# Two fused attention and graph layers on one core: a second buffer for the transposed probabilities, TensorE's `attend` moved, and a wait of GpSimd taken out

## The chip, the cores and the metric

The kernel runs on one core of one Trainium2 chip. The metric is device time in microseconds (us) of that core. All times below are of this kernel before the change.

## The reference

The input is `x` (64, 256, 512), a batch of 64 graphs of 256 nodes with 512 features, and one adjacency matrix `adj` (256, 256) of zeros and ones. Two layers follow each other. Cut to what matters:

```python
# layer 0
mi = x @ Wi.T;  mj = x @ Wj.T                       # Wi, Wj: the halves of W (512, 1024)
deg = a.sum(axis=1)                                  # a = adj as float
h = layernorm(x + deg[None, :, None] * (mi + b) + einsum('ij,bjo->bio', a, mj))
# layer 1: 8 heads of 64
q, k, v = h @ Wq.T + bq, h @ Wk.T + bk, h @ Wv.T + bv
scores = where(adj == 0, -inf, q k^T / 8)
o = softmax(scores) @ v                              # heads side by side again
out = layernorm(h + o @ Wo.T + bo)
```

Everything is in 32-bit floats. The layer norms have no scale or shift.

## The kernel before, in words

The weights stay in SBUF for the whole run. Each is split into a high part, rounded to the matmul's format, and a low part, the rest; so is each activation, and a product is three matmuls: high by high, low by high, high by low. ScalarE makes the high parts (`copy_hi`, lines 569 to 604, `pt_high` line 624), VectorE subtracts them to get the low parts (`low`, `pt_low` line 791); for `x` transposed both are made by GpSimd (`xT_high` line 236, `split_xT` line 252).

The batch elements are taken one by one. A step (`step(b, ...)`, one on each engine) does the attention of element `b`, layer 0 and the projections of element `n = b + 1`, and the output projection `y` of element `b - 1`. There are 64 elements: step 0 stands alone and has no `y`, a hardware loop of 30 passes has two steps each (1 to 60), then come steps 61 and 62, and a last step for element 63. GpSimd's two instructions for `x` transposed, which serve element `b + 2`, are in steps 0 to 61. The order on each engine is written out by hand in its `step`; engines wait for each other by semaphores. All matmuls of TensorE are thus in one fixed queue.

The heads go in pairs, "groups" g = 0 to 3. For each group: `scores` writes the two heads' scores for two groups at a time (`pair`) into the four PSUM banks `attn[0..3]`; VectorE adds the mask and takes the maxima (`maxima`); ScalarE takes the exponentials in place in `probs`; the sums are inverted on VectorE; ScalarE normalises the even head, GpSimd the odd one; `transpose_p` transposes them back into `attn`; `pt_high` and `pt_low` copy them to SBUF as `pT_hi` and `pT_lo`; `attend` multiplies by `v` into the bank `av`; `o_low_part` copies half of the partitions of `av` to `o_part` (ScalarE) and `o_sum` adds the bias and gives `oT` (VectorE); `o_high` and `split_o` split it for `y`.

`pT_hi` and `pT_lo` have room for one group, so `pt_high(b, g, 0)` waits for `av_done` of group g - 1. `av` and `o_part` have room for one group too: `attend(b, g)` waits for `av_read` of group g - 1, which `o_sum` gives. `scores(b, 1)` waits until both `pT_lo` of group 1 are made, since it overwrites the banks that they are read from.

Layer 0 in a step: `mj`, `mi`, `aggregate` on TensorE, the sums into `h` on VectorE, its mean and variance (`norm_stats`, `norm_mean`), on GpSimd `root("h", n)`, line 270, which writes `rstd_h` by a power of -0.5, and on VectorE `norm_apply("h", n, h_row)`, line 843, one instruction for each of two rows of `h` (128x512 each). TensorE's `transpose_h` waits for both. `y_sum(b - 1, 0)`, line 823, adds the first half of `y` to `hb` on VectorE, and the second half of `transpose_h` waits for it.

After `root("h", n)` GpSimd waits for both rows of `norm_apply` (line 309), then does `xT_high(b + 2)` and `split_xT(b + 2)`. In the prologue, for element 1, `xT_high(1)` follows `root("h", 0)` without that wait. SyncE issues the loads and stores; the load of `x` transposed for the next element waits for `xT_split`.

Of the kernel before, what the change touches and what calls it, by code (L numbers as in the profile page):

```python
# [24 lines left out]
F32 = mybir.dt.float32  # L25
# [6 lines left out]
P = 128  # L32
# [7 lines left out]
def build(nc, x, xT, adj, adjT, w0T, b0, wqT, wkT, wvT, woT, bq, bk, bv, bo, out):  # L40
# [16 lines left out]
    with ExitStack() as ctx:  # L57
        def sb(name, shape, dt=F32):
            return ctx.enter_context(nc.sbuf_tensor(name, shape, dt))
# [41 lines left out]
        k_lo = sb("k_lo", [P, C, N], F32R)  # L101
        v_both = sb("v_both", [P, R, HEADS, 2 * DH], F32R)
        probs = sb("probs", [P, 2, 2, R, N])
        pT_hi = sb("pT_hi", [P, 2, R, N], F32R)
        pT_lo = sb("pT_lo", [P, 2, R, N], F32R)
        o_part = sb("o_part", [HALF, 2, N])
        oT = sb("oT", [P, N])
        oT_hi = sb("oT_hi", [P, G, N], F32R)
# [126 lines left out]
        def _(pool):  # L235
# [67 lines left out]
            def step(b, parity, y_=True, ahead=True):  # L303
                n = b + 1
                add_bias(n)
                normalise_odd(b, 0)
                normalise_odd(b, 1)
                root("h", n)
                if ahead: pool.wait_ge(normed["h"], R * (n + 1))
                if ahead: xT_high(b + 2)  # L310
                if ahead: split_xT(b + 2)
                split_o(b, 0)
                split_o(b, 1)
                normalise_odd(b, 2)
                normalise_odd(b, 3)
                if y_: root("out", b - 1)
                split_o(b, 2)
                residual(n, 1 - parity, stored=y_)
                split_o(b, 3)
# [17 lines left out]
        def _(pe):  # L337
            def mm(dst, lhsT, rhs, start, stop):
                return pe.matmul(dst, lhsT, rhs, start=start, stop=stop)  # L339
# [133 lines left out]
            def transpose_p(b, g, i):  # L473
                pe.wait_ge((norm_even_done, norm_odd_done)[i], G * b + g + 1)
                dst = attn[2 * (g % 2) + i][:, :].rearrange("p (k q) -> p k q", k=R)
                for kt in range(R):
                    for r in range(R):
                        last = pe.transpose(dst[:, kt, r * P:(r + 1) * P],  # L478
                                            probs[:, g % 2, i, r, kt * P:(kt + 1) * P], ident[:, :])
                last.then_inc(pt_done, 1)  # L480

            def attend(b, g, first=False):

                if g == 0:
                    pe.wait_ge(read["v"], R * (b + 1))
                pe.wait_ge(pt_read, 2 * (G * b + g) + 2)
                if not (first and g == 0):
                    pe.wait_ge(av_read, G * b + g)
                for i in range(2):
                    terms = [(kt, half) for kt in range(R) for half in (pT_hi, pT_lo)]  # L490
                    for j, (kt, half) in enumerate(terms):
                        last = mm(av[:, i * N:(i + 1) * N], v_both[:, kt, 2 * g + i, :], half[:, i, kt, :],
                                  j == 0, j == len(terms) - 1)
                last.then_inc(av_done, 1)

            def step(b, parity, y_=True, ahead=True):
                n = b + 1
                mj(n, 0)
                scores(b, 0, not y_)
                mj(n, 1)  # L500
                mi(n, 0)
                mi(n, 1)
                aggregate(n, 0)
                aggregate(n, 1)
                transpose_p(b, 0, 0)
                transpose_p(b, 0, 1)
                if y_: y(b - 1, 0)
                transpose_p(b, 1, 0)
                transpose_p(b, 1, 1)
                attend(b, 0, not y_)  # L510
                if y_: y(b - 1, 1)
                transpose_h(n, 0)
                transpose_h(n, 1)
                scores(b, 1)
                attend(b, 1)
                q(n, 0)
                q(n, 1)
                k(n, 0)
                k(n, 1)
                transpose_p(b, 2, 0)  # L520
                transpose_p(b, 2, 1)
                v(n, 0)
                attend(b, 2)
                transpose_p(b, 3, 0)
                transpose_p(b, 3, 1)
                v(n, 1)
                attend(b, 3)

# [39 lines left out]
        def _(act):  # L568
# [54 lines left out]

            def pt_high(b, g, i, first=False):
                act.wait_ge(pt_done, 2 * (G * b + g) + i + 1)
                if i == 0 and not (first and g == 0):
                    act.wait_ge(av_done, G * b + g)
                nc.scalar.copy(pT_hi[:, i, :, :],  # L628
                               attn[2 * (g % 2) + i][:, :].rearrange("p (k q) -> p k q",
                                                                     k=R)).then_inc(pt_hi_done, 1)  # L630

# [13 lines left out]
            def step(b, parity, y_=True, ahead=True):  # L645
                n = b + 1
                mj_high(n, 0)
                exponentials(b, 0)
                mj_high(n, 1)
                exponentials(b, 1)  # L650
                normalise_even(b, 0)
                normalise_even(b, 1)
                pt_high(b, 0, 0, not y_)
                pt_high(b, 0, 1, not y_)
                pt_high(b, 1, 0, not y_)
                pt_high(b, 1, 1, not y_)
                o_low_part(b, 0, not y_)
                hT_high(n, 0)
                hT_high(n, 1)
                o_low_part(b, 1)  # L660
                o_high(b, 0, not y_)
                exponentials(b, 2)
                o_high(b, 1)
                q_high(n, 0)
                exponentials(b, 3)
                normalise_even(b, 2)
                q_high(n, 1)
                k_high(n, 0)
                normalise_even(b, 3)
                k_high(n, 1)  # L670
                pt_high(b, 2, 0)
                pt_high(b, 2, 1)
                o_low_part(b, 2)
                pt_high(b, 3, 0)
                pt_high(b, 3, 1)
                o_high(b, 2)
                o_low_part(b, 3)
                v_high(n, 0)
                v_high(n, 1)
                o_high(b, 3)  # L680
# [51 lines left out]
        def _(dve):  # L732
# [57 lines left out]

            def pt_low(b, g, i):
                dve.wait_ge(pt_hi_done, 2 * (G * b + g) + i + 1)
                V.tensor_tensor(pT_lo[:, i, :, :],  # L793
                                attn[2 * (g % 2) + i][:, :].rearrange("p (k q) -> p k q", k=R),
                                pT_hi[:, i, :, :].bitcast(F32), ALU.subtract).then_inc(pt_read, 1)

            def o_sum(b, g, first=False):

# [50 lines left out]
            def step(b, parity, y_=True, ahead=True):  # L849
                n, other = b + 1, 1 - parity  # L850
                mj_low(n, 0)
                maxima(b, 0, not y_)
                maxima(b, 1, not y_)
                mj_low(n, 1)
                inverse_sums(b, 0)
                mi_sum(n, 0)
                inverse_sums(b, 1)
                mi_sum(n, 1)
                agg_sum(n, 0)
                agg_sum(n, 1)  # L860
                norm_stats("h", n, 0, read["agg"], h_row)
                norm_stats("h", n, 1, read["agg"], h_row)
                norm_mean("h", n)
                pt_low(b, 0, 0)
                pt_low(b, 0, 1)
                norm_apply("h", n, h_row)
                pt_low(b, 1, 0)
                pt_low(b, 1, 1)
                if y_: y_sum(b - 1, 0, other)
                o_sum(b, 0, not y_)  # L870
                if y_: y_sum(b - 1, 1, other)
                hT_low(n, 0)
                hT_low(n, 1)
                maxima(b, 2)
                o_sum(b, 1)
                maxima(b, 3)
                q_low(n, 0)
                if y_: norm_stats("out", b - 1, 0, read["y"], hb_row[other])
                inverse_sums(b, 2)
                if y_: norm_stats("out", b - 1, 1, read["y"], hb_row[other])  # L880
                if y_: norm_mean("out", b - 1)
                inverse_sums(b, 3)
                q_low(n, 1)
                if y_: norm_apply("out", b - 1, hb_row[other])
                k_low_half(n, 0)
                k_low_half(n, 1)
                pt_low(b, 2, 0)
                pt_low(b, 2, 1)
                o_sum(b, 2)
                pt_low(b, 3, 0)  # L890
                pt_low(b, 3, 1)
                o_sum(b, 3)
                v_low(n, 0)
                v_low(n, 1)
# [110 lines left out]
```

## Time and profile before

| | us |
|---|---|
| median of 3 runs | 3103.67 |
| lowest, highest | 3101.49, 3103.95 |
| the profiled execution | 3101.49 |
| its span, first to last instruction | 3099.7 |
| busy in it: TensorE matmuls | 3047.3 (98%) |
| VectorE | 2035.2 (66%) |
| ScalarE | 1660.3 (54%) |
| GpSimd | 1157.2 (37%) |
| mean granted clock of TensorE | 0.993 of full speed |

Times in the rows are microseconds from the start of the span, unless marked ns. PE is TensorE, DVE VectorE, ACT ScalarE, POOL GpSimd. L846 is line 846 of the kernel. The end of a matmul is modelled and lies behind the start of the next one, so starts are what tells how matmuls follow each other. "Idle before" an instruction is the time from the end of the one before it on its engine, and the arrow names what released it. `hT_hi` and `hT_lo` share their memory with `mj_hi` and `mj_lo` and stand under those names; `wo` is the weight of `y`, `wq` of `q`; the name `attn<-k_hi,q_hi` is a matmul of `scores`, `attn<-ident,probs` of `transpose_p`, `proj<-ident,h` of `transpose_h`, `av<-pT_hi,v_both` of `attend`.

### The profile page before, as it was taken

The page shows a single profiled execution, that of the slowest core. Times are in us where ns is not written, and L with a number is a line of the kernel's source. Part 1 is how long each engine was busy: PE and PEld are TensorE (multiplying, and loading weights), DVE is VectorE, ACT ScalarE, POOL GpSimd, SP SyncE. Part 2 cuts the span into 40 slices and gives each one's busy share as a digit, 9 for nine tenths or more (in the row PEclk, how much of TensorE's full clock was granted, in tenths as well). Part 3 has the DMA queues.
Part 4 walks back from the last instruction along what each step waited for, and adds up shares of the span by engine and source line. Part 5 has one row for each costly group of instructions (what it writes and reads, how often), then busy time and mean ns, then how long its engine had stood idle before and what let it go on. Part 6 is the DMA issues. An engine that isn't in the chain of part 4 may idle for free.

```text
span 3099.7 us, 59624 instructions
## 1 busy us (share of the span) xinstructions
PE 3047.3 (98%) x20480; PEld 2688.8 (87%) x20480; DVE 2035.2 (66%) x5644; ACT 1660.3 (54%) x4487; POOL 1157.2 (37%) x1097
## 2 busy tenths in 40 slices
PE   6999999999999999999999999999999999999996
PEld 5888888888888888888888888888888888888885
DVE  5666666666666666666666666666666666666665
ACT  3555555555555555555555555555555555555554
POOL 3333343333333333433333334334333333343332
PEclk8999999999999999999999999999999999999998
DMA  3101101011011011010110110110101101101000
GB/s 129 35 21 41 40 20 41 24 37 41 20 41 41 20 41 38 23 41 20 41 41 20 41 41 20 41 31 30 41 20 41 41 20 41 41 20 41 27 28 21
DMA packets 73002, 108.36 MB, mean 35 GB/s; under 512 B 3600, under 2 KB 36880, under 8 KB 72976
## 3 DMA queue, kind: packets, MB, share of 16 engines
q1 hardware_dynamic: 72976, 108.02, 10.6%
q8 instruction: 15, 0.25, 0.0%
q14 instruction: 11, 0.09, 0.0%
HBM read 74.46 MB, written 33.55 MB: 35 GB/s over the span
## 4 chain that ended last, share of the span: by engine, by line
PE 97%; DVE 1%; DMA 0%; ACT 0%; issue 0%; POOL 0%; SPq 0%; POOLq 0%; DVEq 0%; ACTq 0%
PE proj L339 73%; PE av L339 8%; PE attn L478 7%; PE attn L466 7%; PE proj L416 2%; DMA hb<-in_w0T 0%; DMA xb<-in_x 0%; ACT probs L612 0%; DVE h L846 0%; DVE pT_lo L793 0%; POOL xb L259 0%; DVE probs L778 0%; DVE wi_lo L898 0%; POOL var_eps_h L273 0%; DVE h L821 0%
## 5 line engine op out<-in xcount | busy, mean ns | idle before, releaser
L612 ACT ACTIVATE probs<-probs,exp_bias 128x256 f32<-128x256 f32 x1024 | 508.8, 499 | 180.3 <-DVE exp_bias L784 180.3
L281 POOL TENSOR_TENSOR oT_lo<-oT,oT_hi 128x256 fp32r<-128x256 f32 x256 | 189.3, 739 | 1040.8 <-ACT oT_hi L643 1040.8
L628 ACT CAST pT_hi<-attn 128x512 fp32r<-128x512 f32 x512 | 275.5, 591 | 457.9 <-PE av L339 253.6
L803 DVE SCALAR_TENSOR_TENSOR oT<-av,bv_cols,o_part 64x256 f32<-64x256 f32 x512 | 243.3, 475 | 379.4 <-ACT o_part L636 291.7
L248 POOL TENSOR_TENSOR probs<-probs,row_inv 128x512 f32<-128x512 f32 x256 | 263.7, 1040 | 454.1 <-DVE row_inv L789 454.1
L793 DVE TENSOR_TENSOR pT_lo<-attn,pT_hi 128x512 fp32r<-128x512 f32 x512 | 327.3, 681 | 120.5 <-ACT pT_hi L628 118.5
L636 ACT COPY o_part<-av 64x512 f32<-64x512 f32 x256 | 149.3, 583 | 479.9 <-PE av L339 478.3
L778 DVE CUSTOM_DVE_ANT_0 probs<-attn,mask_add 128x256 f32<-128x256 f32 x1024 | 372.0, 420 | 13.4 <-issue 3.3
L339 PE MATMUL proj<-mj_hi,wq_hi 128*128 128x256 f32 x1024 | 289.0, 282 | 1.5 <-DVE mj_lo L738 1.5
L339 PE MATMUL proj<-mj_hi,wq_lo 128*128 128x256 f32 x1024 | 288.9, 282 | 0.0
L339 PE MATMUL proj<-mj_lo,wq_hi 128*128 128x256 f32 x1024 | 288.7, 282 | 0.0
L339 PE MATMUL proj<-mj_hi,wk_hi 128*128 128x256 f32 x1024 | 287.9, 281 | 0.0
L339 PE MATMUL proj<-mj_hi,wk_lo 128*128 128x256 f32 x1024 | 287.9, 281 | 0.0
L339 PE MATMUL proj<-mj_lo,wk_hi 128*128 128x256 f32 x1024 | 287.9, 281 | 0.0
L339 PE MATMUL av<-pT_hi,v_both 128*128 128x256 f32 x1024 | 269.3, 296 | 8.2 <-DVE pT_lo L793 4.7
L478 PE MATMUL attn<-ident,probs 128*128 128x128 f32 x2048 | 267.5, 274 | 9.4 <-ACT probs L621 5.4
L478 PEld LDWEIGHTS attn<-ident,probs 128*128 128x128 f32 x2048 | 235.9, 141 | 27.1 <-ACT probs L621 6.1
L339 PE MATMUL av<-pT_lo,v_both 128*128 128x256 f32 x1024 | 257.5, 284 | 0.0
L621 ACT ACTIVATE probs<-probs,row_inv 128x256 f32<-128x256 f32 x512 | 230.9, 501 | 11.8 <-DVE row_inv L789 11.7
L738 DVE TENSOR_TENSOR mj_lo<-proj,mj_hi 128x512 fp32r<-128x512 f32 x256 | 170.4, 686 | 88.8 <-ACT mj_hi L571 88.7
L571 ACT CAST mj_hi<-proj 128x512 fp32r<-128x512 f32 x256 | 142.6, 583 | 158.5 <-PE proj L416 102.0
L815 DVE SCALAR_TENSOR_TENSOR h<-proj,deg,xb 128x512 f32<-128x512 f32 x128 | 96.1, 751 | 197.9 <-PE proj L339 195.5
(98 smaller groups left out, 8633.0 us busy)
## 6 DMA issues: line engine op xcount, KB each, us to landing
xT_raw<-in_xT SPq DMA_DIRECT2D x64, 512.0 KB, 4.6
xb<-in_x SPq DMA_DIRECT2D x64, 512.0 KB, 5.3
out<-hb SPq DMA_DIRECT2D x64, 512.0 KB, 3.3
probs<-in_w0T SPq DMA_DIRECT2D x1, 1024.0 KB, 6.8
hb<-in_w0T SPq DMA_DIRECT2D x1, 1024.0 KB, 8.9
probs<-in_wqT SPq DMA_DIRECT2D x1, 1024.0 KB, 5.1
hb<-in_wkT SPq DMA_DIRECT2D x1, 1024.0 KB, 5.9
probs<-in_wvT SPq DMA_DIRECT2D x1, 1024.0 KB, 5.2
```

The source lines that it names most:

```text
L248: pool.tensor_tensor(probs[:, g % 2, 1, :, :], probs[:, g % 2, 1, :, :], row_inv[:, g % 2, R:2 * R].unsqueeze(2).to_broadcast([P, R, N]), ...
L281: pool.tensor_tensor(oT_lo[:, g, :], oT[:, :], oT_hi[:, g, :].bitcast(F32), ALU.subtract).then_inc(o_split, 1)
L339: return pe.matmul(dst, lhsT, rhs, start=start, stop=stop)
L466: last = pe.matmul(attn[2 * (g % 2) + i][:, r * N:(r + 1) * N], q_[home, g, r * P:(r + 1) * P], k_[home, g, :], start=(r == 0 and j == 0), ...
L478: last = pe.transpose(dst[:, kt, r * P:(r + 1) * P], probs[:, g % 2, i, r, kt * P:(kt + 1) * P], ident[:, :])
L612: last = nc.scalar.activation(e, e, ACT.Exp, bias=exp_bias[:, g % 2, s:s + 1], scale=SCALE, accum_out=row_sum[:, g % 2, s:s + 1])
L621: last = nc.scalar.activation(e, e, ACT.Copy, scale=row_inv[:, g % 2, r:r + 1])
L628: nc.scalar.copy(pT_hi[:, i, :, :], attn[2 * (g % 2) + i][:, :].rearrange("p (k q) -> p k q", k=R)).then_inc(pt_hi_done, 1)
L738: V.tensor_tensor(dst, src, high.bitcast(F32), ALU.subtract).then_inc(read[kind], 1)
L778: last = V.tensor_tensor_reduce(out=probs[:, g % 2, i, r, :], in0=attn[2 * (g % 2) + i][:, r * N:(r + 1) * N], in1=mask_add[:, r, :], scal ...
L793: V.tensor_tensor(pT_lo[:, i, :, :], attn[2 * (g % 2) + i][:, :].rearrange("p (k q) -> p k q", k=R), pT_hi[:, i, :, :].bitcast(F32), ALU.s ...
L803: last = V.scalar_tensor_tensor(out=oT[i * HALF:(i + 1) * HALF, :], in0=av[0:HALF, i * N:(i + 1) * N], scalar=bv_cols[:, 2 * g + i:2 * g + ...
```

## The change

`pT_hi` and `pT_lo` get a second buffer, chosen by `g % 2`, and `pt_high` waits for the `attend` of two groups before instead of one. On TensorE `attend(b, 1)` is put ahead of `scores(b, 1)`, and `transpose_p(b, 3, ...)` ahead of `attend(b, 2)`. On ScalarE `o_low_part(b, 0)` goes ahead of `pt_high(b, 1, ...)`, `k_high(n, 1)` behind `pt_high(b, 2, ...)`, and `o_low_part(b, 2)` behind `pt_high(b, 3, ...)`; on VectorE `y_sum(b - 1, 0)` and `o_sum(b, 0)` go ahead of `pt_low(b, 1, ...)`, `k_low_half(n, 1)` behind `pt_low(b, 2, ...)`, and `o_sum(b, 2)` behind `pt_low(b, 3, ...)`. On GpSimd the wait for `normed["h"]` ahead of `xT_high(b + 2)` is taken out; the waits inside `xT_high` stay. The last step's order is the same as before.

```diff
-        pT_hi = sb("pT_hi", [P, 2, R, N], F32R)
-        pT_lo = sb("pT_lo", [P, 2, R, N], F32R)
+        pT_hi = sb("pT_hi", [P, 2, 2, R, N], F32R)
+        pT_lo = sb("pT_lo", [P, 2, 2, R, N], F32R)
...
                 root("h", n)
-                if ahead: pool.wait_ge(normed["h"], R * (n + 1))
                 if ahead: xT_high(b + 2)
                 if ahead: split_xT(b + 2)
...
                 transpose_h(n, 1)
+                attend(b, 1)
                 scores(b, 1)
-                attend(b, 1)
...
                 v(n, 0)
-                attend(b, 2)
                 transpose_p(b, 3, 0)
                 transpose_p(b, 3, 1)
+                attend(b, 2)
                 v(n, 1)
...
                 act.wait_ge(pt_done, 2 * (G * b + g) + i + 1)
-                if i == 0 and not (first and g == 0):
-                    act.wait_ge(av_done, G * b + g)
-                nc.scalar.copy(pT_hi[:, i, :, :],
+                if i == 0 and not (first and g < 2):
+                    act.wait_ge(av_done, G * b + g - 1)
+                nc.scalar.copy(pT_hi[:, g % 2, i, :, :],
...
                 pt_high(b, 0, 1, not y_)
+                o_low_part(b, 0, not y_)
                 pt_high(b, 1, 0, not y_)
                 pt_high(b, 1, 1, not y_)
-                o_low_part(b, 0, not y_)
...
                 norm_apply("h", n, h_row)
+                if y_: y_sum(b - 1, 0, other)
+                o_sum(b, 0, not y_)
                 pt_low(b, 1, 0)
                 pt_low(b, 1, 1)
-                if y_: y_sum(b - 1, 0, other)
-                o_sum(b, 0, not y_)
```

GpSimd in the loop's first step, before. L309 is the register arithmetic of the wait for `normed["h"]`, L238 and L240 that of the waits inside `xT_high`:

```order
L273 TENSOR_TENSOR var_eps_h<-mean_var_h,eps_cols 128x2
L276 TENSOR_TENSOR rstd_h<-var_eps_h,power_cols 128x2
L309 REGISTER_ALU
L238 ISA
L241 TENSOR_TENSOR xT_hi<-xT_raw,zero 128x1024
L254 TENSOR_TENSOR xT_lo<-xT_raw,xT_hi 128x1024
L281 TENSOR_TENSOR oT_lo<-oT,oT_hi 128x256 x2
```

and with the change:

```order
L273 TENSOR_TENSOR var_eps_h<-mean_var_h,eps_cols 128x2
L276 TENSOR_TENSOR rstd_h<-var_eps_h,power_cols 128x2
L238 ISA
L240 REGISTER_ALU
L241 TENSOR_TENSOR xT_hi<-xT_raw,zero 128x1024
L254 TENSOR_TENSOR xT_lo<-xT_raw,xT_hi 128x1024
L281 TENSOR_TENSOR oT_lo<-oT,oT_hi 128x256 x2
```

The instructions are in the same order; only the wait ahead of `xT_hi` is gone.

VectorE at the norm of `h` in the same step, before (`hb<-proj,hb` is `y_sum`, `mj_lo<-proj,mj_hi` here `hT_low`):

```order
L841 BN_AGGR mean_var_h<-stats_h 128x2 x2
L793 TENSOR_TENSOR pT_lo<-attn,pT_hi 128x512 x2
L846 TENSOR_SCALAR h<-h,mean_var_h,rstd_h 128x512 x2
L793 TENSOR_TENSOR pT_lo<-attn,pT_hi 128x512 x2
L825 ISA
L827 TENSOR_TENSOR hb<-proj,hb 128x512
L803 SCALAR_TENSOR_TENSOR oT<-av,bv_cols,o_part 64x256 x2
L825 REGISTER_ALU
L827 TENSOR_TENSOR hb<-proj,hb 128x512
L738 TENSOR_TENSOR mj_lo<-proj,mj_hi 128x512 x2
```

and with the change, whose line numbers are one less from here on:

```order
L840 BN_AGGR mean_var_h<-stats_h 128x2 x2
L792 TENSOR_TENSOR pT_lo<-attn,pT_hi 128x512 x2
L845 TENSOR_SCALAR h<-h,mean_var_h,rstd_h 128x512 x2
L824 ISA
L826 TENSOR_TENSOR hb<-proj,hb 128x512
L802 SCALAR_TENSOR_TENSOR oT<-av,bv_cols,o_part 64x256 x2
L792 TENSOR_TENSOR pT_lo<-attn,pT_hi 128x512 x2
L824 REGISTER_ALU
L826 TENSOR_TENSOR hb<-proj,hb 128x512
L737 TENSOR_TENSOR mj_lo<-proj,mj_hi 128x512 x2
```

The two `pT_lo` of group 1 now come behind the first `y_sum` and `o_sum` of group 0.

ScalarE in the same place, before:

```order
L628 CAST pT_hi<-attn 128x512
L625 REGISTER_ALU
L628 CAST pT_hi<-attn 128x512
L636 COPY o_part<-av 64x512
L571 CAST mj_hi<-proj 128x512 x2
```

and with the change:

```order
L635 COPY o_part<-av 64x512
L624 ISA
L627 CAST pT_hi<-attn 128x512
L624 REGISTER_ALU
L627 CAST pT_hi<-attn 128x512
L570 CAST mj_hi<-proj 128x512 x2
```

The copy of `av` of group 0 now comes first, then the two high parts of group 1.

## Rows read from the trace of the kernel before

**Rows 1.** The page: TensorE's clock in 40 slices; the chain by engine.

```profile
PEclk8999999999999999999999999999999999999998
PE 97%; DVE 1%; DMA 0%; ACT 0%; issue 0%; POOL 0%; SPq 0%; POOLq 0%; DVEq 0%; ACTq 0%
```

**Rows 2.** A steady step: window, its us, engines' busy us (instructions), clock, DMA.

```profile
1007.95:1055.38 47.43, 47.43 (x323) 41.89 (x322) 31.47 (x88) 25.73 (x70) 18.00 (x18) 1.00 0.10 33
```

**Rows 3.** TensorE's waits, the longest: us in total, times, longest.

```profile
PE proj L339 <- DVE wj_lo L898: 12.4, 1, 12.4
```

**Rows 4.** The steady step, TensorE in order of time: start, us, instruction.

```profile
1026.47 1.03 PE L478 MATMUL attn<-ident,probs 128*128 128x128 f32 x8
1027.26 0.36 PE L339 MATMUL av<-pT_hi,v_both 128*128 128x256 f32 x1
1031.11 1.03 PE L416 MATMUL proj<-ident,h 128*128 128x128 f32 x8
1032.08 0.39 PE L466 MATMUL attn<-k_hi,q_hi 64*128 64x256 f32 x2
1034.76 0.28 PE L339 MATMUL proj<-mj_hi,wq_hi 128*128 128x256 f32 x1
```

**Rows 5.** The same step, GpSimd; [idle before, and who released it].

```profile
1025.60 0.70 POOL L276 TENSOR_TENSOR rstd_h<-var_eps_h,power_cols 128x2 f32<-128x2 f32 x1
1027.57 1.89 POOL L241 TENSOR_TENSOR xT_hi<-xT_raw,zero 128x1024 fp32r<-128x1024 f32 x1 [1.26 <-DVE h L846]
```

**Rows 6.** The same step, VectorE.

```profile
1026.34 1.00 DVE L846 TENSOR_SCALAR h<-h,mean_var_h,rstd_h 128x512 f32<-128x512 f32 x2
1030.38 0.68 DVE L827 TENSOR_TENSOR hb<-proj,hb 128x512 f32<-128x512 f32 x1
1030.98 0.95 DVE L803 SCALAR_TENSOR_TENSOR oT<-av,bv_cols,o_part 64x256 f32<-64x256 f32 x2
```

**Rows 7.** The same step, ScalarE.

```profile
1028.56 1.08 ACT L628 CAST pT_hi<-attn 128x512 fp32r<-128x512 f32 x2 [4.03 <-PE av L339]
1029.66 0.58 ACT L636 COPY o_part<-av 64x512 f32<-64x512 f32 x1
```

**Rows 8.** The prologue, GpSimd and VectorE in order of time.

```profile
33.48 0.71 POOL L276 TENSOR_TENSOR rstd_h<-var_eps_h,power_cols 128x2 f32<-128x2 f32 x1
34.15 1.89 POOL L241 TENSOR_TENSOR xT_hi<-xT_raw,zero 128x1024 fp32r<-128x1024 f32 x1
34.22 4.58 DVE L846 TENSOR_SCALAR h<-h,mean_var_h,rstd_h 128x512 f32<-128x512 f32 x2 [0.87 <-POOL rstd_h L276]
36.12 2.40 POOL L254 TENSOR_TENSOR xT_lo<-xT_raw,xT_hi 128x1024 fp32r<-128x1024 f32 x1
```

**Rows 9.** Line 846, all executions: ns min/median/max, first and last start.

```profile
L846 DVE TENSOR_SCALAR h<-h,mean_var_h,rstd_h x128: 537/544/2556, 34.2 to 3018.7; 128x512 f32<-128x512 f32 x128
```

**Rows 10.** Step 0: VectorE, GpSimd and TensorE in order of time.

```profile
78.32 1.25 DVE L793 TENSOR_TENSOR pT_lo<-attn,pT_hi 128x512 fp32r<-128x512 f32 x2
78.75 0.71 POOL L276 TENSOR_TENSOR rstd_h<-var_eps_h,power_cols 128x2 f32<-128x2 f32 x1
79.72 0.36 PE L339 MATMUL av<-pT_hi,v_both 128*128 128x256 f32 x1 [1.84 <-DVE pT_lo L793]
```

**Rows 11.** Two stretches, columns as in rows 2; the clock reads 0.50.

```profile
80.36:83.76 3.40, 2.96 (x16) 2.59 (x16) 1.93 (x5) 2.37 (x5) 3.10 (x2) 0.50 0.00 0
3056.90:3063.50 6.60, 3.58 (x17) 3.61 (x18) 2.93 (x6) 4.06 (x12) 1.04 (x1) 0.50 0.00 0
```

**Rows 12.** Last step, TensorE after a wait; the clock of the stretch.

```profile
3050.36 0.50 PE L339 MATMUL proj<-wo_hi,oT_hi 128*128 128x512 f32 x1 [1.29 <-POOL oT_lo L281]
3050.00:3054.00 4.00, 3.07 (x12) 2.17 (x12) 1.93 (x10) 2.00 (x8) 0.30 (x1) 1.00 0.00 0
```

**Rows 13.** Second half of the steady step, VectorE.

```profile
1051.57 0.97 DVE L803 SCALAR_TENSOR_TENSOR oT<-av,bv_cols,o_part 64x256 f32<-64x256 f32 x2 [2.24 <-ACT o_part L636]
1052.56 1.29 DVE L793 TENSOR_TENSOR pT_lo<-attn,pT_hi 128x512 fp32r<-128x512 f32 x2
```

More of the change, by code:

```diff
@@ L491, in attend @@
                     for j, (kt, half) in enumerate(terms):
-                        last = mm(av[:, i * N:(i + 1) * N], v_both[:, kt, 2 * g + i, :], half[:, i, kt, :],
+                        last = mm(av[:, i * N:(i + 1) * N], v_both[:, kt, 2 * g + i, :], half[:, g % 2, i, kt, :],
                                   j == 0, j == len(terms) - 1)
@@ L669, in step @@
                 normalise_even(b, 3)
-                k_high(n, 1)
                 pt_high(b, 2, 0)
                 pt_high(b, 2, 1)
-                o_low_part(b, 2)
+                k_high(n, 1)
                 pt_high(b, 3, 0)
                 pt_high(b, 3, 1)
+                o_low_part(b, 2)
                 o_high(b, 2)
@@ L792, in pt_low @@
                 dve.wait_ge(pt_hi_done, 2 * (G * b + g) + i + 1)
-                V.tensor_tensor(pT_lo[:, i, :, :],
+                V.tensor_tensor(pT_lo[:, g % 2, i, :, :],
                                 attn[2 * (g % 2) + i][:, :].rearrange("p (k q) -> p k q", k=R),
-                                pT_hi[:, i, :, :].bitcast(F32), ALU.subtract).then_inc(pt_read, 1)
+                                pT_hi[:, g % 2, i, :, :].bitcast(F32), ALU.subtract).then_inc(pt_read, 1)
             def o_sum(b, g, first=False):
@@ L885, in step @@
                 k_low_half(n, 0)
-                k_low_half(n, 1)
                 pt_low(b, 2, 0)
                 pt_low(b, 2, 1)
-                o_sum(b, 2)
+                k_low_half(n, 1)
                 pt_low(b, 3, 0)
                 pt_low(b, 3, 1)
+                o_sum(b, 2)
                 o_sum(b, 3)
```

## The prediction

> **What bounds the kernel now.** I read the chain of waits first: TensorE holds 97% of it, and the clock line under it shows full speed, 2.4 GHz, in every slice but the first and the last ([rows 1]). Then one steady step, from the first matmul of one `mj` to that of the next: 47.43 us, TensorE busy for all of them ([rows 2]). The table of waits says the same from the other side: TensorE's longest wait of all is 12.4 us at the very start, and between 100 and 3040 us it has none ([rows 3] holds the largest). So nothing can be gained inside a step but the small bubbles between kinds of matmul. Anything that makes TensorE wait once in a step is paid some 60 times. The question for each edit is only whether some instruction now comes later than TensorE asks for it.
>
> **The order of TensorE.** In the first half `attend(b, 1)` now stands ahead of `scores(b, 1)`. Same matmuls, and the switch from the transposes to the half-height score matmuls, and from those to full height, are there once each in both orders: 2.68 us from the first score matmul to the first of `q` ([rows 4]). I cost it at nothing, bounds -0.2 and +0.2 us a step (the 0.18 us by which 0.97 us, eight transposes ahead of `scores`, exceed 0.79 us, eight ahead of `attend`, [rows 4]); it comes back at the next switch. In the second half `transpose_p(b, 3)` moves ahead of `attend(b, 2)`: nothing, with the same bound.
>
> What the new place of `attend(b, 1)` does change is when it asks. Eight transposes ahead of an `attend` take 0.79 us ([rows 4]), so behind `transpose_h`, which starts at 1031.11, it asks at 1031.90. It needs both `pT_lo` of group 1, and on VectorE these now stand behind `y_sum(b-1, 0)` and `o_sum(b, 0)`, which itself needs ScalarE's `o_part`.
>
> **Without any collision** that is in time. ScalarE was released by the end of `attend(b, 0)` at 1028.56 and would now do `o_part` there, 0.58 us ([rows 7]), to 1029.14. VectorE's `o_sum` starts 0.04 later, the two `pT_lo` 0.99 us after it and end 1.29 us on ([rows 13]): 1029.18 + 0.99 + 1.29 = 1031.46. TensorE's first matmul comes 0.15 us after such an end (79.57 to 79.72, [rows 10]): 1031.61, 0.29 us before it is asked for. In the second half, `attend(b, 2)` and its `o_sum` come under 1 us later than now; that `o_sum` ended at 1052.54 ([rows 13]), so now by 1053.5, and `attend(b, 3)` asks 0.96 us before the step's end ([rows 2]), at 1054.4. The copies of `q`, `k`, `hT` and the softmax of groups 2 and 3 stay or come earlier. The second buffer of `pT` takes away one wait of ScalarE (`av_done` of the group before), but `o_low_part`, which needs the same `av_done`, now stands ahead: nothing either way. SyncE's loads hang on `xT_split`, earlier than now: nothing.
>
> **The wait taken from GpSimd.** This is where I expect the time to go. Today GpSimd ends `rstd` at 1026.30, waits for both rows of `norm_apply`, and starts `xT_hi` at 1027.57 ([rows 5]). VectorE applies the norm meanwhile, 1026.34 to 1027.34 ([rows 6]). With the wait gone `xT_hi` follows `rstd` at once. The trace has this order exactly once, in the prologue, where no such wait stands: `rstd` at 33.48, `xT_hi` at 34.15, `xT_lo` at 36.12, and `norm_apply` at 34.22 took 4.58 us for its two rows instead of 1.00 ([rows 8]). All other 126 of them took about 544 ns; the longest is 2556 ([rows 9]). The second row ended 0.28 us after the end of `xT_lo` (38.80 against 38.52). The distance from the start of `rstd` to the start of `norm_apply` is 0.74 us there and 0.74 us in the steady step (1025.60 to 1026.34), so I expect the same picture in every step that has an `xT_hi`: b = 0 to 61.
>
> The Trainium skill, "SBUF — State Buffer", section "Who interferes with whom", says that a VectorE instruction in a two-port mode and a GpSimd instruction exclude each other, the first to start keeping the shared ports for its whole length. By that rule each row of the norm waits out a whole GpSimd instruction; sharing in proportion would cost about 1 us instead and give no wait of TensorE. The two rows of [rows 8], 4.58 us with both, agree with the rule.
>
> Worked out for a step with `y`, from the prologue's 5.32 us between the start of `rstd` and the end of the second row (33.48 to 38.80): the norm ends at 1025.60 + 5.32 = 1030.92. The next VectorE instruction starts 0.08 before that end, `y_sum` to `o_sum` takes 0.60 (1030.38 to 1030.98, [rows 6]), then 0.99 + 1.29: 1030.84 + 0.60 + 0.99 + 1.29 = 1033.72. TensorE starts `attend(b, 1)` at 1033.87 instead of 1031.90: **a wait of 1.97 us**. `transpose_h` itself, asked at 1031.11, gets its norm at 1031.07: just covered; its second half needs `y_sum(b-1, 0)`, about 0.1 us late, and that lies inside the 1.97. Behind the wait everything moves with TensorE, so nothing is added later. Bounds: nothing below (only the first row blocked, see C), 3.6 us above (the whole delay of the norm, no cover). 61 steps x 1.97 = 120 us. Step 0 has no `y` as cover: its norm ends at 78.75 + 5.32 = 84.07 ([rows 10]), and the same sum brings `q` there 2.9 us later. Together 123 us.
>
> **The clock.** In step 0 TensorE sat idle 1.84 us before `attend` ([rows 10]), and from 80.36 on the granted clock is 0.50, 1.2 GHz, for at least 3.40 us ([rows 11]): some 1.7 us of work lost. Before 3050.36 it sat idle 1.29 us and the clock stayed at 1.00 ([rows 12]). The new wait, counted as the trace counts idle time (from the modelled end of the last transpose, 0.24 us after the next start), is 1.73 us: nearer to the first. Bounds: no fall in any of 61 steps, 0 us; a fall in all, 61 x 1.7 = 104 us. As the waits are nearly as long as that of step 0, I take nine in ten: 55 x 1.7 = 94 us. The share is the weakest number here.
>
> **Sum.** 3101.49 (the profiled execution: span 3099.7 and 1.8 around it) + 123 + 94 = 3318.5. The median of the runs is 2.2 us above that execution: 3320.7; taken as 3320.
>
> **Rivals.**
> A. The forecast: collision, a wait of about 2 us a step, and the clock falls behind most of them. 3320, its own range 3270 to 3340. Chance 0.56.
> B. The same wait, but 1.73 us idle, being 0.1 short of the one that was followed by a fall, leaves the clock at 2.4 GHz: 3103.7 + 123 = 3227. For it: no fall after 1.29 us; against it: the distance to 1.84 is the smaller. Chance 0.24.
> C. The one on the other side, not slower: the second row of the norm slips in between `xT_hi` and `xT_lo`. `xT_hi` starts 0.67 us after `rstd` does ([rows 8]), at 1026.27, and lasts 1.89; the first row ends 0.28 later, 1028.44, the second 0.46 later still, 1028.90. The chain behind it gives 1028.82 + 0.60 + 0.99 + 1.29 = 1031.70, TensorE's matmul 1031.85, just before it asks, and TensorE never waits: 3104. It is decided by which starts first; in the prologue `xT_lo` was ahead of the second row both in place and in time (36.12 + 2.40 + 0.28 = 38.80), against C. That GpSimd's instruction starts late in the loop and the norm goes first altogether gives the same 3104. Chance 0.13.
> D. The clock stays low for longer stretches, as near the end, where it is at 0.50 for 6.60 us without a break ([rows 11]): 3.3 us a step, 3103.7 + 123 + 61 x 3.3 = 3428. There TensorE idled nearly half of the time, here it doesn't. Chance 0.05.
> E. The bubbles at the switches shrink by the bound of 0.2 us a step, with no wait: 3104 - 12 = 3092. Chance 0.02.
>
> **How the numbers follow.** A and B are slower, 0.80, with D 0.85; C is no change (within 0.2%, 6 us, about what a measurement of this kernel tells from none), 0.13; E is faster, 0.02. The range runs from below B to the upper end of A, 3210 to 3340; it also holds a share of falls anywhere between none and all.
>
> **What would show it.** In the changed profile: the norm line on `h` with a mean near 2300 ns instead of 544 (right) or 544 (C); GpSimd's `xT_hi` without idle time before it; a wait of TensorE's `av` on `pT_lo`, some 61 times, near 1.7 us by the trace's count; a step of 49.4 us (B) or 51.1 (A); clock digits of 8 or 9 in all slices of the clock line with a mean near 0.96 (A), or 0.99 (B). If the step is still 47.43 us, the collision step is wrong. If `av` waits but by far less, the part that was misjudged is what stands between the norm and `pT_lo` on VectorE.

## The result, and the profile after

| | us, median | lowest, highest |
|---|---|---|
| before (4 runs) | 3102.58 | 3100.74, 3103.95 |
| with the change (4 runs) | 3232.11 | 3230.65, 3233.85 |

The ratio is 1.0418, 95% interval 1.04 to 1.0436: the change makes the kernel 129.5 us slower. The forecast was 3320 with a range of 3210 to 3340; the time lies in the range, but it is that of rival B (3227), not that of the forecast, whose own range was 3270 to 3340. The wait of TensorE came as worked out. The clock, which was to fall behind nine waits in ten, fell behind four of 61.

The steady step of the changed kernel, GpSimd, VectorE and TensorE, in order of time on each (start, us, instruction). It answers to [rows 4 to 6]:

```profile
1119.66 0.70 POOL L276 TENSOR_TENSOR rstd_h<-var_eps_h,power_cols 128x2 f32<-128x2 f32 x1
1120.33 1.89 POOL L241 TENSOR_TENSOR xT_hi<-xT_raw,zero 128x1024 fp32r<-128x1024 f32 x1
1122.30 2.47 POOL L254 TENSOR_TENSOR xT_lo<-xT_raw,xT_hi 128x1024 fp32r<-128x1024 f32 x1
...
1120.40 4.66 DVE L845 TENSOR_SCALAR h<-h,mean_var_h,rstd_h 128x512 f32<-128x512 f32 x2
1124.98 0.68 DVE L826 TENSOR_TENSOR hb<-proj,hb 128x512 f32<-128x512 f32 x1
1125.58 0.96 DVE L802 SCALAR_TENSOR_TENSOR oT<-av,bv_cols,o_part 64x256 f32<-64x256 f32 x2
1126.57 1.29 DVE L792 TENSOR_TENSOR pT_lo<-attn,pT_hi 128x512 fp32r<-128x512 f32 x2
...
1125.16 1.21 PE L415 MATMUL proj<-ident,h 128*128 128x128 f32 x8
1127.91 0.39 PE L338 MATMUL av<-pT_hi,v_both 128*128 128x256 f32 x1 [1.54 <-DVE pT_lo L792]
```

`xT_hi` follows `rstd` at once, without idle time; the norm starts 0.07 us behind it and takes 4.66 us for its two rows instead of 1.00; then `y_sum`, `o_sum` and two `pT_lo` stand between it and `attend(b, 1)`. The last `pT_lo` ends at 1127.86, TensorE starts at 1127.91. Without the wait it would have asked 0.79 after 1125.16, at 1125.95: 1.96 us.

Three more views of it: the norm's line over all executions (ns min/median/max), TensorE's waits (us in total, times, longest), and the same steady step as one stretch (columns as in [rows 2]); with them the chain of waits by engine:

```profile
L845 DVE TENSOR_SCALAR h<-h,mean_var_h,rstd_h x128: 543/2108/2635, 35.4 to 3150.8; 128x512 f32<-128x512 f32 x128
```

```profile
PE av L338 <- DVE pT_lo L792: 99.1, 65, 1.8
```

```profile
1102.00:1151.41 49.41, 47.87 (x323) 41.78 (x322) 35.18 (x88) 25.90 (x70) 18.05 (x18) 1.00 0.10 32
```

```profile
PE 77%; DVE 16%; issue 6%; DMA 0%; ACT 0%; POOL 0%; DVEq 0%; SPq 0%; POOLq 0%
```

The median norm row is 2108 ns where it was 544 ([rows 9]). The step takes 49.41 us and TensorE is busy for 47.87 of it, where both were 47.43 ([rows 2]). `attend` on `pT_lo` is the largest wait now; before, nothing in the middle of the run made TensorE wait ([rows 3]). VectorE stands in the chain with 16% where it had 1% ([rows 1]): the chain goes from the norm through `pT_lo` once in each step. It is never GpSimd that the chain shows, although GpSimd is the cause: time in which an instruction is held up counts as the instruction's own.

Where they are: the profiled execution is 132.3 us longer than the profiled one of before (3233.8 and 3101.49). From the first `mj` matmul of a step to that of the next, 57 of the 61 steps take 49.40 to 49.43 us and four take 50.87 to 50.89: 61 x 1.97 = 120.2 and 4 x 1.47 = 5.9. Step 0 takes 49.5 instead of 45.7: 3.8. Sum 129.9; the rest is ahead of step 0 and in the last step.

### The profile page after: what moved, and what is told of

Read it like the earlier page. It is cut to its first block, busy times and chain, and to the rows that moved or that the text cites. A ratio compares the mean times of both kernels' runs of the same rounds, so it can differ in the third digit from the quotient of the medians.

```text
span 3232.0 us, 59563 instructions
## 1 busy us (share of the span) xinstructions
PE 3082.5 (95%) x20480; PEld 2689.6 (83%) x20480; DVE 2266.2 (70%) x5644; ACT 1670.3 (52%) x4487; POOL 1159.1 (36%) x1097
## 4 chain that ended last, share of the span: by engine, by line
PE 77%; DVE 16%; issue 6%; DMA 0%; ACT 0%; POOL 0%; DVEq 0%; SPq 0%; POOLq 0%
PE proj L338 60%; PE attn L465 6%; PE av L338 6%; DVE pT_lo L792 5%; DVE h L845 4%; PE attn L477 4%; DVE stats_h L834 2%; DVE oT L802 2%; DVE h L820 1%; DVE hb L826 1%; DVE mean_var_h L840 0%; DMA hb<-in_w0T 0%; DMA xb<-in_x 0%; ACT probs L611 0%; POOL xb L259 0%
## 5 line engine op out<-in xcount | busy, mean ns | idle before, releaser
L338 PE MATMUL proj<-mj_hi,wq_hi 128*128 128x256 f32 x1024 | 296.9, 290 | 1.5 <-DVE mj_lo L737 1.5
L338 PEld LDWEIGHTS av<-pT_hi,v_both 128*128 128x128 f32 x1024 | 195.6, 191 | 121.8 <-DVE pT_lo L792 112.9
L845 DVE TENSOR_SCALAR h<-h,mean_var_h,rstd_h 128x512 f32<-128x512 f32 x128 | 294.3, 2339 | 0.9 <-POOL rstd_h L276 0.9
```

Of the source, the lines that this page charges most:

```text
L845: V.tensor_scalar(row(r), row(r), mean_var[which][:, r, 0:1], rstd[which][:, r:r + 1], ALU.subtract, ALU.mult).then_inc(normed[which], 1)
```

## The experiments

Two theories came out of the prediction. L: a VectorE and a GpSimd instruction can't both use SBUF in certain forms, the later one waits for the whole of the earlier, and this one collision, with what stands behind it on VectorE, is the loss. R: a good part of it is the new order. Others are named where they are tested. All ratios are to the kernel before.

### The wait put back, and the wait alone taken out

The first is the change with the wait back:

```diff
                 root("h", n)
+                if ahead: pool.wait_ge(normed["h"], R * (n + 1))
                 if ahead: xT_high(b + 2)
```

> The change with GpSimd's wait for both rows of the norm put back, nothing else. Theory L (the norm on VectorE is held up by the GpSimd instruction that started before it, and that is the whole loss): the norm line is back at 544 ns, no wait of attend on pT_lo in the steady steps, a step of 47.4 us, 3103 us. Rival R (a good part of the loss is the new order: pT_lo of group 1 behind y_sum and o_sum, attend ahead of scores): the step stays above 47.6 us and attend still waits; with half of the loss 3165 us.

Measured: 3107.19 us, ratio 1.0012 (1.0003 to 1.0022). Every one of the 61 steps takes 47.43 us again. So 125 of the 129.5 us hang on that one wait. What is left, 4.8 us by the medians, lies beyond the interval and comes with the new order, but none of it is in the steady step. The part that the trace places is in step 0: from its first `mj` to that of step 1 this profile has 48.06 us and that of before 45.74, 2.3 us more. There no `y` stands between `attend(b, 0)` and `attend(b, 1)`, and `attend(b, 1)` waits for `pT_lo`, now behind `o_sum`. TensorE in step 0 of this kernel:

```profile
82.89 1.52 PE L416 MATMUL proj<-ident,h 128*128 128x128 f32 x8
86.05 0.58 PE L339 MATMUL av<-pT_hi,v_both 128*128 128x256 f32 x1 [1.64 <-DVE pT_lo L793]
```

Before, the only second wait in this step was one of 0.44 us ahead of `scores(b, 1)`. Beside that difference of 1.2 us the clock has a part in the 2.3: its stretch at 1.2 GHz in this step is 6.8 us long here and 3.4 in the kernel before ([rows 11]). I had not priced that: the prediction took the order as free in all steps from the cover that the steady step has. This profiled execution is 7.0 us longer than that of before in all; what it has beyond step 0 is in the prologue and the last step, and I can't tell that from the spread of one kernel's runs (3101.06 to 3107.34 for the kernel before, next to this one).

The second is the kernel before, with line 309 alone taken out:

```diff
                 root("h", n)
-                if ahead: pool.wait_ge(normed["h"], R * (n + 1))
                 if ahead: xT_high(b + 2)
```

> The kernel before with only GpSimd's wait for the norm taken out; order and buffers as before. Theory L: the norm is held up just as in the change (about 2100 and 2600 ns), but the loss comes out elsewhere: here y_sum(b-1, 0) stands behind both pT_lo, and the second half of transpose_h waits for it. Norm end 1030.98 (as in the change, 5.40 after rstd starts), y_sum from 1030.90 + 1.21 to 1032.79, matmul 0.15 later against 1031.55 asked: 1.4 us a step, a step of 48.8 us, with step 0 (2 us) 3102.6 + 61 x 1.4 + 2 = 3190 us. Rival R (the new order is what costs): this kernel is no slower than before, 3103 us.

Measured: 3189.58 us, ratio 1.0281 (1.0264 to 1.0298); the step takes 48.80 us. The same collision in another order comes out at another instruction. VectorE and TensorE of this kernel, in a steady step:

```profile
1495.88 4.66 DVE L845 TENSOR_SCALAR h<-h,mean_var_h,rstd_h 128x512 f32<-128x512 f32 x2
1500.46 1.28 DVE L792 TENSOR_TENSOR pT_lo<-attn,pT_hi 128x512 fp32r<-128x512 f32 x2
1501.66 0.68 DVE L826 TENSOR_TENSOR hb<-proj,hb 128x512 f32<-128x512 f32 x1
...
1500.65 0.60 PE L415 MATMUL proj<-ident,h 128*128 128x128 f32 x4
1502.39 0.66 PE L415 MATMUL proj<-ident,h 128*128 128x128 f32 x4 [1.14 <-DVE hb L826]
```

The norm takes the same 4.66 us, but now the second half of `transpose_h` waits, for `y_sum`, since that stands behind both `pT_lo`. R falls: this kernel would be no slower by it. What the new order does is to set the price of the collision: 1.97 us a step in the order of the change, 1.37 in the old one.

### The same GpSimd work in shorter instructions

The change, with `xT_hi` and `xT_lo` in halves:

```diff
-                pool.tensor_tensor(xT_hi[:, :, :].rearrange("p c n -> p (c n)"),
-                                   xT_raw[:, :, :].rearrange("p c n -> p (c n)"),
-                                   zero[:, :].to_broadcast([P, C * N]), ALU.add).then_inc(xT_hi_done, 1)
+                for part in (slice(0, 2), slice(2, 4)):
+                    pool.tensor_tensor(xT_hi[:, part, :].rearrange("p c n -> p (c n)"),
+                                       xT_raw[:, part, :].rearrange("p c n -> p (c n)"),
+                                       zero[:, :].to_broadcast([P, 2 * N]), ALU.add).then_inc(xT_hi_done, 1)
...
-                pool.wait_ge(xT_hi_done, n + 1)
-                pool.tensor_tensor(xT_lo[:, :, :], xT_raw[:, :, :], xT_hi[:, :, :].bitcast(F32),
-                                   ALU.subtract).then_inc(xT_split, 1)
+                pool.wait_ge(xT_hi_done, 2 * (n + 1))
+                for part in (slice(0, 2), slice(2, 4)):
+                    last = pool.tensor_tensor(xT_lo[:, part, :], xT_raw[:, part, :],
+                                              xT_hi[:, part, :].bitcast(F32), ALU.subtract)
+                last.then_inc(xT_split, 1)
```

> The change, with GpSimd's xT_hi and xT_lo each cut into two instructions of half the columns: the same GpSimd work at the same place, no wait. Theory L (the norm waits for the end of whichever GpSimd instruction started first, whole instructions only): the first row waits about 1.0 us for the first half, the second for the second half; the norm takes about 2.3 us instead of 4.7, ends at 1028.6, before o_part is there; attend(b, 1) does not wait, a step of 47.4 us, 3103 us. Rival S (the two engines share the ports in proportion, so that what counts is the amount of GpSimd work, not how it is cut): the norm still takes over 4 us, the step stays at 49.4 us, 3232 us.

Measured: 3103.62 us, ratio 1.0002 (0.9993 to 1.0012), every steady step 47.43 us but one of 47.45. Step 0 takes 49.4 us, 3.7 more than before: the new order, what is left of the hold-up and a stretch at 1.2 GHz of 10.2 us instead of 3.4 all lie in it. A part comes back ahead of it, where the hold-up in the prologue is shorter (step 0 begins at 60.3 us instead of 61.1). GpSimd and VectorE:

```profile
1456.14 2.22 POOL L242 TENSOR_TENSOR xT_hi<-xT_raw,zero 128x512 fp32r<-128x512 f32 x2
1458.44 2.62 POOL L256 TENSOR_TENSOR xT_lo<-xT_raw,xT_hi 128x512 fp32r<-128x512 f32 x2
...
1456.22 2.43 DVE L848 TENSOR_SCALAR h<-h,mean_var_h,rstd_h 128x512 f32<-128x512 f32 x2
1460.16 1.29 DVE L795 TENSOR_TENSOR pT_lo<-attn,pT_hi 128x512 fp32r<-128x512 f32 x2
```

The norm is through after 2.43 us instead of 4.66, with GpSimd's work unchanged, started at the same place, and without any wait between the two. So what counts is how long each GpSimd instruction is, since the norm's rows get their turn between two of them. Sharing in proportion falls. That the second row was held for longer than one half alone (1259 ns) fits too, if the first row in turn held up the second `xT_hi` half, which took 1222 ns where the first took 1042.

### The norm in odd pieces

The change, with each row of the norm of `h` cut at column 255:

```diff
                 for r in range(R):
-                    V.tensor_scalar(row(r), row(r), mean_var[which][:, r, 0:1], rstd[which][:, r:r + 1],
-                                    ALU.subtract, ALU.mult).then_inc(normed[which], 1)
+                    cuts = (slice(0, 255), slice(255, 512)) if which == "h" else (slice(0, 512),)
+                    for cut in cuts:
+                        last = V.tensor_scalar(row(r)[:, cut], row(r)[:, cut], mean_var[which][:, r, 0:1],
+                                               rstd[which][:, r:r + 1], ALU.subtract, ALU.mult)
+                    last.then_inc(normed[which], 1)
```

> The change, with each row of the norm of h as two VectorE instructions of 255 and 257 columns instead of one of 512. An even row of 512 passes at 460 ns a row, start to start, under the 608 of the adds that read PSUM, so it moves two elements a cycle. Theory P (only this two-port form is held up by GpSimd, and an odd count doesn't get it): four instructions of about 330 ns, 1.4 us in all, no delay by GpSimd, attend does not wait, a step of 47.4 us, 3103 us. Rival Q (any VectorE instruction that reads and writes SBUF alone is held up): the norm takes 4.6 us or more, a step of at least 49.4 us, 3232 us or more.

Measured: 3314.76 us, ratio 1.0683 (1.0665 to 1.0701). VectorE in a step with `xT_hi`, and in the one near the end that has none:

```profile
1555.95 5.10 DVE L847 TENSOR_SCALAR h<-h,mean_var_h,rstd_h 128x255 f32<-128x255 f32 x4
...
3231.75 1.38 DVE L847 TENSOR_SCALAR h<-h,mean_var_h,rstd_h 128x255 f32<-128x255 f32 x4
```

Theory P's number is wrong, but the kernel didn't make what P is about. Undisturbed, four pieces take 1.38 us and start 323 ns apart; the whole rows of 512 columns start 460 ns apart. By the mean piece of 256 columns, (460 - 323) / (512 - 256) is about 0.53 ns a column; the adds that read PSUM start 0.60 us apart for 512 columns (1124.98 and 1125.58 above). At half the rate, the starts of the odd pieces would lie some 460 ns apart. So they kept the fast form, in which the norm is held up, and P was not tested. The Trainium skill, "VectorE: DVE Perf Modes", section "What auto-detection actually checks", asks for this form that the outermost dimensions of source and destination be both even or equal. The rate of the odd pieces agrees: source and destination have 255 columns each, which is odd but equal. I had read past it.

Q, that every VectorE instruction on SBUF alone is held, falls by the trace of before. The small `bn_aggr` behind the statistics of the output reads and writes SBUF alone, and it starts while GpSimd normalises an odd head. One such place, VectorE and GpSimd, and the two tiles of that line over all executions (ns min/median/max):

```profile
140.47 0.25 DVE L841 BATCH_NORM_AGGREGATE mean_var_out<-stats_out 128x2 f32<-128x6 f32 x2
139.87 2.04 POOL L248 TENSOR_TENSOR probs<-probs,row_inv 128x512 f32<-128x512 f32 x2 [1.98 <-DVE row_inv L789]
...
L841 DVE BATCH_NORM_AGGREGATE mean_var_h<-stats_h x128: 148/165/182, 30.9 to 3017.0; 128x2 f32<-128x6 f32 x128
L841 DVE BATCH_NORM_AGGREGATE mean_var_out<-stats_out x128: 147/166/185, 140.5 to 3094.3; 128x2 f32<-128x6 f32 x128
```

The first normalisation runs from 139.87 to 140.9, and the `bn_aggr` that starts at 140.47 is through before that. 124 of the 128 on `out` start under a GpSimd instruction, and they take no longer than those on `h`, for which GpSimd waits. It is a very short instruction; a long one of the kind is not in these traces. Of the long `pT_lo`, which read PSUM, 253 of 512 start under a GpSimd instruction, and these take 677 to 694 ns, where the median of the others is 681.

What the kernel with pieces did show is the clock. TensorE's wait is 2.42 us a step in all (the steps without a fall take 49.85), in two places: 0.23 us idle ahead of `transpose_h`, and ahead of `attend` the same 1.54 us as in the change. The clock fell in 40 of 61 steps, where the change's 1.97 us had four. This led to the next pair.

### The wait made longer

The change, with an add on VectorE whose result nobody uses, into a buffer of its own:

```diff
                 o_sum(b, 0, not y_)
+                for _ in range(1): V.tensor_tensor(filler[:, 0:128], bo_rows[:, 0:128], bo_rows[:, 0:128], ALU.add)
                 pt_low(b, 1, 0)
```

> The change, with one idle add of 128 columns (SBUF only, result unused) on VectorE between o_sum(b, 0) and pT_lo of group 1: about 0.21 us more of TensorE's wait, 2.18 instead of 1.97 us. It asks what the clock falls hang on: 4 steps of 61 had one in the change, about 41 of 61 in the kernel with the norm in pieces, whose wait was 2.42. Theory T (the length of the wait decides, and between 2.0 and 2.4 us it tips over): some 10 to 40 falls, 3232 + 13 + about 1.5 us for each fall above 4, 3255 to 3300 us. Rival U (the pieces of the norm did it, or the place of the wait in the step, and the length doesn't matter): 4 falls or so, 3245 us.

Measured: 3293.53 us, one run. The wait is 2.18 us as meant (49.61 us in the steps without a fall), and the clock fell in 36 of 61.

The second has two adds of 384 columns, into a buffer of their own each:

> As the one before, with two idle adds of 384 columns: about 0.95 us more, a wait of 2.92 us and a step of 50.35 us without a fall. Theory T: a fall in nearly every one of the 61 steps, 1.5 us each: 3232 + 58 + 57 x 1.5 = 3375 us. Rival U: few falls, 3290 us.

Measured: 3402.80 us, one run. The two steps without a fall take 50.4 us, so the wait is 3.0 us, a little more than the 2.92 meant; falls in 59 of 61 steps, 19 of them 6.8 us long instead of 3.4.

The granted clock of the middle of the run in the four kernels, the change, the norm in pieces, the short and the long filler (columns as in [rows 2]; the clock is the third number from the end), and one of the change's four falls:

```profile
120.00:3000.00 2880.00, 2790.44 (x18604) 2435.57 (x18603) 2045.53 (x5114) 1507.09 (x4077) 1048.42 (x988) 1.00 0.10 32
1277.70:1281.10 3.40, 3.40 (x28) 3.18 (x25) 2.45 (x12) 1.20 (x5) 0.73 (x1) 0.51 0.00 0
```

```profile
120.00:3000.00 2880.00, 2778.82 (x18117) 2418.43 (x18116) 2019.51 (x5103) 1464.28 (x3973) 1017.16 (x963) 0.98 0.09 31
```

```profile
120.00:3000.00 2880.00, 2780.58 (x18250) 2429.53 (x18249) 2020.79 (x5076) 1474.31 (x3998) 1028.39 (x970) 0.98 0.09 31
```

```profile
120.00:3000.00 2880.00, 2743.30 (x17628) 2394.21 (x17627) 1994.19 (x4960) 1425.81 (x3867) 993.52 (x937) 0.96 0.09 30
```

| wait a step, us | steps with a fall to 1.2 GHz, of 61 | kernel's time, us |
|---|---|---|
| 1.37 (the kernel before, without the wait of GpSimd) | 0 | 3190 |
| 1.97 (the change) | 4 | 3232 |
| 2.18 (short filler) | 36 | 3294 |
| 2.42 (norm in pieces) | 40 | 3315 |
| 3.0 (long filler) | 59 | 3403 |

U falls: at the same place in the step, 0.21 us more of wait take the falls from 4 to 36. T holds for the share of steps: it goes up with the time that TensorE loses in a step. The time moves by far more than the wait: 0.21 us x 61 = 13 us are the longer wait, 32 more falls at 1.5 us are 48, together 61; measured 61.

The length doesn't say which wait is followed by a fall. In the change all 61 are alike, 1.54 us by the trace's count, and four are followed by one. And the wait of 1.84 us in step 0, the one of [rows 10], is also in the last kernel of the next section, 5.3 us earlier, and there no fall follows (TensorE, then the clock of the stretch around it):

```profile
74.41 0.36 PE L340 MATMUL av<-pT_hi,v_both 128*128 128x256 f32 x1 [1.84 <-DVE pT_lo L794]
41.00:110.00 69.00, 65.88 (x455) 58.39 (x454) 39.46 (x111) 35.72 (x94) 23.22 (x19) 1.00 0.09 31
```

What makes the difference is not shown. In these kernels a longer wait also makes the step longer, and no run changes one without the other.

### The same collision where it costs once

The prologue of the kernel before has it too, [rows 8], and TensorE waits there for that norm. One wait:

```diff
             root("h", 0)
+            pool.wait_ge(normed["h"], R)
             xT_high(1)
```

> The kernel before with one wait added: in the prologue GpSimd waits for both rows of norm_apply(0) before xT_high(1), as it does in every later step. Theory L: the 4.58 us of that norm become 1.00, and TensorE's transpose_h, which waits for it alone, comes 3.6 us earlier; what comes behind is free by then, so 3099 us, 3.6 less. Rival V (the loads and splits of the last weights set the end of the prologue): no change, 3102.5 us.

Measured: 3098.26 us, ratio 0.9986 (0.9977 to 0.9995). The last one has also:

```diff
             norm_mean("h", 0)
-            split_weight(3)
             norm_apply("h", 0, h_row)
+            split_weight(3)
```

> As the one before, and besides VectorE's split of wk (split_weight(3)) moved from ahead of norm_apply(0) to behind it. In the kernel before, GpSimd's var_eps of two columns took 2.15 us there instead of 0.20, lying under that split, a VectorE subtraction with two SBUF inputs that had started 0.16 us earlier. Theory L, the other way round (VectorE's instruction started first, GpSimd is held up): var_eps takes 0.20 us, rstd is ready 2 us earlier, the norm too; transpose_h comes 5.6 us earlier than in the kernel before: 3097 us. Rival V: no change, 3102.5 us; rival W (var_eps is slow there for another reason, as the first such instruction): 3099 us and var_eps still at 2.1 us.

Measured: 3097.75 us, ratio 0.9982 (0.9973 to 0.9991). Both are faster than the kernel before by 4.5 and 5.0 us, and neither interval holds 1: V falls. Between the two the medians can't tell. Their traces can. VectorE, GpSimd and TensorE in the prologue, with the wait alone:

```profile
31.18 2.26 DVE L899 TENSOR_TENSOR wk_lo<-hb,wk_hi 128x2048 fp32r<-128x2048 f32 x1
34.31 1.00 DVE L847 TENSOR_SCALAR h<-h,mean_var_h,rstd_h 128x512 f32<-128x512 f32 x2 [0.88 <-POOL rstd_h L276]
...
31.34 2.15 POOL L273 TENSOR_TENSOR var_eps_h<-mean_var_h,eps_cols 128x2 f32<-128x2 f32 x1 [4.64 <-DVE mean_var_h L842]
...
35.37 1.97 PE L417 MATMUL proj<-ident,h 128*128 128x128 f32 x8 [6.51 <-DVE h L847]
```

and with the split moved as well:

```profile
32.77 1.00 DVE L847 TENSOR_SCALAR h<-h,mean_var_h,rstd_h 128x512 f32<-128x512 f32 x2 [1.10 <-POOL rstd_h L276]
33.68 2.29 DVE L899 TENSOR_TENSOR wk_lo<-hb,wk_hi 128x2048 fp32r<-128x2048 f32 x1
...
31.75 0.20 POOL L273 TENSOR_TENSOR var_eps_h<-mean_var_h,eps_cols 128x2 f32<-128x2 f32 x1 [4.64 <-DVE mean_var_h L842]
33.85 3.87 POOL L241 TENSOR_TENSOR xT_hi<-xT_raw,zero 128x1024 fp32r<-128x1024 f32 x1 [1.12 <-DVE h L847]
...
33.83 1.97 PE L417 MATMUL proj<-ident,h 128*128 128x128 f32 x8 [4.57 <-DVE h L847]
```

`transpose_h` begins at 38.86 in the kernel before, 35.37 with the wait and 33.83 with both. In the second, `wk_lo` is no longer ahead, and `var_eps` takes 0.20 us where it took 2.15: W falls. The hold-up went to `xT_hi`, 3.87 us instead of 1.89, which nobody waits for there. So it works in both directions, and it is the order of starting that decides.

## Why the prediction was right, and where it wasn't

- **What bounds the kernel.** Right: 47.43 us a step was all TensorE, and what one step lost came back 61 times.
- **The order of TensorE, at nothing.** Right for the steady step, to 0.01 us (47.43 with the wait put back). Wrong for step 0, which I had looked at only for the collision: 2.3 us there.
- **The cover of `attend(b, 1)` without a collision, 0.29 us.** Right: no wait in any steady step with the wait put back, and none in the halves, where the norm ended 1.4 us later than undisturbed.
- **The wait taken from GpSimd.** Right in mechanism, place and size. The norm's end was forecast 5.32 us after `rstd` starts and came 5.40 after. The step was forecast at 49.4 us without a fall and took 49.40. The rule of the Trainium skill ("SBUF — State Buffer", "Who interferes with whom") by which the later of the two waits for the whole of the earlier agrees with the runs: 4.66 us for the norm's two rows in the change, 2.43 with halves and, the other way round, 2.15 instead of 0.20 for `var_eps` in the prologue.
- **Step 0.** 2.9 us forecast, 3.8 measured; its stretch at half clock was 6.8 us long instead of 3.4.
- **The clock.** This is the step that failed: "I take nine in ten: 55 x 1.7 = 94 us". It was 4 x 1.47 = 6 us. The level (1.2 GHz), the length of a fall (3.4 us) and what it costs (1.7 forecast, 1.47 measured) were about right; the number of falls was too high by a factor of nearly 14. I had placed the new wait between one of 1.29 us idle that was followed by no fall and one of 1.84 that was, and gone with the nearer. The trace of the change counts 1.54 us idle in front of `attend`, not 1.73, since part of the wait fell into the middle of `transpose_h` (1.21 us for eight transposes instead of 1.03). By the same reckoning 1.54 lies no longer nearer to 1.84. The runs with a longer wait show that the share turns within 0.2 us of it, so no row of before could have told it; and the 1.84 us themselves are followed by a fall in one kernel and by none in another. That the time still lies in the range is because the range was drawn to take in B. That rival B deserved more than 0.24 follows from this; the distance between two rows is no share.
- **C**, the second row slipping in between, did not happen in any of 62 steps with `xT_hi`; it did happen when the GpSimd instructions were cut.

## What to carry to other kernels

A wait that seems to protect nothing may keep two engines from meeting. Before taking one out, look for a place in the same trace where the two instructions run in the order that they would then have; here one row of the prologue, 4.58 us instead of 1.00, told what 61 steps would do. If they must overlap, short GpSimd instructions give VectorE its turn; here, where GpSimd has time to spare, that cost nothing measurable in the steady step. And in this kernel one wait of TensorE of about 2 us in a step of 49 is at an edge: a little more of it costs several times its own length through the clock.

## What the runs showed of the hardware that I had not expected

- The share of waits that are followed by a fall to 1.2 GHz goes from none in 61 at 1.37 us to 4 at 1.97, 36 at 2.18 and 59 at 3.0. In the change the four falls come 791.8 us apart, every 16 steps, so it isn't chance which wait is followed by one.
- A held-up instruction shows no idle time. VectorE's norm "took" 2.1 and 2.6 us and GpSimd's two-column `var_eps` 2.15; the views of waits and the chain name the held one and never the one that holds.
- GpSimd's instructions gave way a little too: `xT_lo` 2.47 us in the change where it was 2.40, and a half of `xT_hi` 1222 ns where the other took 1042.
